# Sliding-window attention on eight cores: two rows of Wq asked for ahead of x, and Q of the first chunks in another order

## The edit

GpSimd asks for rows 0 and 1 of Wq before it waits for the first chunk of x, and for the other six after it. TensorE computes all eight rows of Q for chunks 0 and 1 before it transposes chunks 2 and 3, and then all eight rows of Q for these. The programs of VectorE, ScalarE and the load queue of x are unchanged.

```diff
             for c in (0, 1):
                 t_x("pj", c)
-            qk("Q", 0, four, range(4), arriving=True)
+            qk("Q", 0, four, range(6), arriving=True)
+            for g in four:
+                qk("Q", 0, [g], (6, 7), arriving=True)
             for c in (2, 3):
                 t_x("wide", c)
-            qk("Q", 1, four, range(4), "wide", arriving=True)
-            for kc in (4, 5):
-                qk("Q", 0, four, [kc], arriving=True)
-                qk("Q", 1, four, [kc], arriving=True)
-            for s in range(2):
-                for g in four:
-                    qk("Q", s, [g], (6, 7), arriving=True)
+            qk("Q", 1, four, range(4), "wide")
+            for g in four:
+                qk("Q", 1, [g], range(4, 8))
             qk("K", 0, four, range(4), arriving=True)
...
+            load_w("q", wq, wq_h, range(2))
             p.wait_ge(x_in[0], 16)
-            load_w("q", wq, wq_h, range(8))
+            load_w("q", wq, wq_h, range(2, 8))
             load_w("k", wk, wk_h, range(8))
             load_w("v", wv, wv_h, range(8))
```

## What the kernel has to compute

```python
xn = layernorm(x)                                   # x: [16, 2048, 1024]
q, k, v = xn @ Wq.T, xn @ Wk.T, xn @ Wv.T           # 16 heads of 64
scores = q . k / sqrt(64)                           # chunks of 128 queries: own and previous chunk of keys
attn = softmax(where(band, scores, -inf))           # the 128 keys up to the query's own position
s = (attn @ v) @ Wo.T
q_lhs = int8(round(xn / lhs_scale)); q_rhs = int8(round(rhs / rhs_scale))
g = silu((q_lhs @ q_rhs) * lhs_scale * rhs_scale)
x = x + s * g
```

## Where the time went without the edit

| | |
|---|---|
| time, median of 3 runs | 760.46 us (676.7 to 800.43) |
| profiled execution | 677.69 us, span 676.2 us on its slowest core |
| TensorE busy | 647.1 us, 96% of the span |
| VectorE, ScalarE, GpSimd busy | 442.3, 345.9, 187.3 us |
| chain that ended last | TensorE 93%, DMA 2%, issue 2%, VectorE 2% |
| transfers of wq, median from issue to landing | 12.7 us |

### Its profile

One profiled execution on the slowest core, in us unless ns is written; L12 is line 12 of the kernel. 1 busy time (PEld: TensorE's weight loads), 2 busy tenths in 40 slices (PEclk: granted clock), 3 DMA queues, 4 the chain that ended last, 5 costly groups with the idle time before them and its releaser, 6 DMA issues.

```text
span 676.2 us, 16975 instructions; the slowest of 8 cores (673.0 to 676.2 us)
## 1 busy us (share of the span) xinstructions
PE 647.1 (96%) x5698; PEld 418.8 (62%) x5764; DVE 442.3 (65%) x943; ACT 345.9 (51%) x480; POOL 187.3 (28%) x277
## 2 busy tenths in 40 slices
PE   2999899999999999999999999999999999999996
PEld 1784476566666666666666666666666666666653
DVE  5447557766666676666667666766766676654476
ACT  3435876355555455555544554555455555544441
POOL 6101580323223332222222222223322322311132
PEclk9999999999999999999999999999999999999999
DMA  8998379555666553546564454656443567542045
GB/s 196 171 193 259 79 85 209 102 98 124 140 141 142 130 97 91 113 134 142 141 135 65 115 131 122 141 141 143 122 75 102 125 142 141 111 126 52 31 124 171
DMA packets 109091, 86.20 MB, mean 127 GB/s; under 512 B 91088, under 2 KB 91600, under 8 KB 109008
## 3 DMA queue, kind: packets, MB, share of 16 engines
q1 hardware_dynamic: 103968, 76.56, 48.6%
q0 software_dynamic: 4608, 8.39, 8.7%
q10 hardware_dynamic: 432, 0.16, 0.1%
HBM read 54.69 MB, written 16.78 MB: 106 GB/s over the span
## 4 chain that ended last, share of the span: by engine, by line
PE 93%; DMA 2%; issue 2%; DVE 2%; ACT 1%; POOL 0%; DVEq 0%; ACTq 0%; POOLq 0%
PE pj L207 46%; PE pj L201 31%; PE psc L284 5%; PE pj L304 3%; PE pj L305 2%; PE psc L201 2%; DMA wq<-wqt 2%; PE psc L207 1%; PE pj L160 1%; PE psc L273 1%; DMA xs<-x 1%; PE pj L254 0%; ACT xnt L787 0%; POOL xr L997 0%; DVE zz L528 0%
## 5 line engine op out<-in xcount | busy, mean ns | idle before, releaser
L997 POOL TENSOR_TENSOR xr<-tt,xr 128x512 f32<-128x512 f32 x63 | 92.1, 1464 | 325.4 <-DVE tt L540 325.3
L825 ACT ACTIVATE ee<-psc 128x1024 bf16<-128x1024 f32 (+1 forms) x128 | 121.2, 1003 | 6.7 <-PE psc L284 6.2
L201 PE MATMUL pj<-xnt,wq 128*128 128x256 bf16 x960 | 116.1, 277 | 3.0 <-DMA wq<-wqt 3.0
L207 PE MATMUL pj<-wo,aot 128*128 128x512 bf16 x474 | 112.4, 379 | 4.2 <-issue 1.4
L207 PE MATMUL pj<-qrhs,qlt 128*128 128x512 bf16 x481 | 113.9, 379 | 1.8
L207 PE MATMUL pj<-wv,xnt 128*128 128x512 bf16 x477 | 112.9, 379 | 1.5 <-ACT xnt L787 0.7
L201 PE MATMUL pj<-xnt,wk 128*128 128x256 bf16 x960 | 112.0, 273 | 0.0
L201 PEld LDWEIGHTS pj<-xnt,wq 128*128 128x128 bf16 x960 | 94.2, 99 | 22.2 <-issue 4.2
L201 PEld LDWEIGHTS pj<-xnt,wk 128*128 128x128 bf16 x960 | 93.0, 98 | 16.8
L517 DVE RECIPROCAL sm<-pj 128x4 f32<-128x4 f32 x128 | 22.6, 177 | 113.0 <-PE pj L305 112.7
L809 ACT CAST vv<-pj 128x512 bf16<-128x512 f32 x60 | 35.0, 593 | 96.4 <-PE pj L207 96.4
(11 more groups left out here) (104 smaller groups left out, 674.1 us busy)
## 6 DMA issues: line engine op xcount, KB each, us to landing
xs<-x SPq DMA_DIRECT2D x32, 512.0 KB, 6.5
xr<-x SPq DMA_DIRECT2D x32, 512.0 KB, 5.2
y<-xr SPq DMA_DIRECT2D x31, 512.0 KB, 5.0
wq<-wqt POOLq DMA_DIRECT2D x8, 256.0 KB, 12.7
wk<-wkt POOLq DMA_DIRECT2D x8, 256.0 KB, 20.7
wv<-wvt POOLq DMA_DIRECT2D x8, 256.0 KB, 32.8
wo<-wot POOLq DMA_DIRECT2D x8, 256.0 KB, 10.6
gg<-rhst SPq DMA_DIRECT2D x3, 512.0 KB, 5.0
```

Source lines behind the costliest of these rows:

```text
L201: ins = t.matmul(p[:, m * 256:(m + 1) * 256], w[:, o:o + 128], xnt[s % 2][:, kc * 256:(kc + 1) * 256], start=(kc == 0 and m == 0), stop=(k ...
L207: return t.matmul(p, src[:, off + kc * step:off + kc * step + 128], w[:, kc * 1024 + h * 512:kc * 1024 + (h + 1) * 512], start=(kc == 0), ...
L825: a.activation(o, i, AF.Exp, scale=0.125).then_inc(exped, 1)
L997: p.tensor_tensor(r, tt[h], r, ALU.add).then_inc(added, 1)
```

## Expected

TensorE was taken as bound in the first 36 us by Wq's rows and its own matmuls; 1.9 us and about 1 us, given as about +2.5 us in all, led to 680.0 us against 677.69 us, range 676.5 to 684.0.

## Timing with the edit

New time over old: 1.0103, so slower.

The changed kernel took 684.52 us (median of 6 runs, 683.36 to 760.32), the kernel before 677.92 us. The ratio is 1.0103 with a 95% interval of 1.009 to 1.0115: slower by about 7.0 us. The profiled execution took 684.51 us, span 683.0 us; the median span of its cores is 680.8 us on one die and 680.9 us on the other, against 674.7 and 674.2 us before. (In some executions of either kernel the cores of a die ran slower throughout; that is where medians such as 760.46 us come from, and the ratios leave these out.)

The account below looks back on a forecast made before the run.

Parts of the forecast that it names:

- Its two terms, 1.9 and about 1 us: At the start of K: 1.9 us later behind the eighth row of Wq, about 1 us waiting for PSUM banks.
- the early rows bring nothing: First 36 us: two rows asked for earlier remove some 3 us of waits, but this cannot be kept.
- the wait saved at the start: TensorE's waits for the first two rows of Wq, until 14.56 and 17.55 us; some 3 us would go.
- the eighth row sets the start of what follows: Eighth row of Wq lands near 26.4 us; all work of chunks 2 and 3 follows, K 1.9 us later.
- The forecast start of K, 37.1 us: 26.4 us, then 14 matmuls (1.5), transposes (1.3), wait for their copies (0.9), 64 matmuls of chunks 2 and 3 (7.0).
- The base: TensorE before the change: K taken to start at 35.24 us, from which the 1.9 us delay was counted.
- the second cost: Copies and VectorE's maximum some 5 us later delay ScalarE taking Q from PSUM; K may wait about 1 us for banks.
- priced at 0.11 us each: TensorE behind the eighth row of Wq: 14 matmuls at 0.11 us each, 1.5 us in all.

## Afterwards

### Why the prediction was wrong

**The outcome and its cause.** The forecast was 680.0 us, 2.3 us above the profiled 677.69 us, in a range up to 684.0 us. Its two terms, 1.9 and about 1 us, make 2.9 us and were said to give about 2.5 us. Measured were 684.52 us, ratio 1.0103 (1.009 to 1.0115), some 7.0 us more. The main cause is that the transposes of chunks 2 and 3 were moved behind the eighth row of Wq: on core 0 they began at 27.02 us instead of 20.66 us. With them alone put back ahead of the last four rows, the rest of the change kept, the kernel took 679.02 us, ratio 1.0025, so 5.3 of the 7.0 us came back. The loss lies in the order alone (684.07 us with the new order and the rows asked for as before, against 676.91 us with the early rows and the old order).

**Where the 7 us are.** From ratios to the kernel before (677.1 to 677.3 us in these runs): with the late transposes but Q copied out early and TensorE's waits filled with dummy matmuls, the loss is 2.9 us; with the copies back in their place it is 6.1 us; with the waits unfilled too, which is the changed kernel, it is 7.0 us. So 2.9 us are work of TensorE that moved behind the eighth row, 3.2 us the chain of copies, and about 0.9 us the clock. The last has overlapping intervals (1.0075 to 1.0105 against 1.009 to 1.0115) and is an estimate. Of the 2.9 us the transposes and the wait for their copies are about 1.9 us (1.06 and 0.86 us on core 0); the dummy matmuls may add a little to it. The 1.9 us and the chain's 3.2 us together are near the 5.3 us that came back with the transposes.

**Right: the early rows bring nothing.** It was said that the wait saved at the start cannot be kept, since the eighth row comes no earlier. With the early rows alone the ratio was 0.9991 (0.9981 to 1.0001). In the new order the eighth row released TensorE at 24.84 to 26.49 us over the eight cores, and at 24.58 to 26.18 us with all rows asked for behind x.

**Right in kind, 1 us short: the eighth row sets the start of what follows.** It was forecast near 26.4 us and came within that span. Its term was 1.9 us and measured 2.9 us. The forecast start of K, 37.1 us, was near: with the chain of copies and the clock out of the way K began at 35.19 to 37.02 us over the cores. The base was wrong: it was core 2, where K began at 35.24 us before, and the other seven had begun at 31.88 to 33.99 us. From the middle of the cores to the middle K began 3.0 us later (33.0 to 36.0 us). What set core 2 back is known in part: its second row of Wq came late (17.55 us), and its next 24 matmuls took 5.28 us, where core 3 took 4.02 us.

**Wrong: the second cost, "about 1 us", was the larger one, 3.2 us.** The forecast followed the late transposes through VectorE's first maximum to ScalarE, which copies Q of chunks 0 and 1 out of PSUM behind a scaling, and put 1 us on K's wait for it; that wait was 0.80 us and shorter stops. It left out VectorE's own copies: this engine copies Q of chunks 2 and 3 only behind the third and the fourth of its maxima, and K needs those banks as well. From the copies of chunks 2 and 3 to the last copy of Q this chain took 15.7 us (23.33 to 39.02 us on core 2 before, 27.52 to 43.20 us on core 0 after), and before the change it ended some 0.4 us ahead of need, with no wait of TensorE in the profile to betray it. Moved by 6.4 us, it made K wait 1.39 and 0.22 us for VectorE on core 0. Two kernels that both had TensorE's waits for rows filled, and differed only in when Q is copied out, took 683.03 and 679.89 us: 3.1 us. The Trainium skill (TensorE: Matmul & The Clock Gate, "Architectural detail: the array is 16× 32×32, not 1× 128×128") calls the queues of ScalarE and VectorE strictly first in, first out. The trace agrees: on core 0 the matmuls of Q ended at 36.09 us, and their banks stood full until 38.64 us, because a maximum queued ahead of their copies was not done.

**Missing: the clock, about 0.9 us.** The matmuls were priced at 0.11 us each, the full pace. On core 7 TensorE stopped four times for a row between 20 and 26.3 us, and its granted clock was 0.55 and 0.50 in the next two stretches of 5 us: 14 matmuls took 3.15 us where core 0 took 1.69 us, and the 64 of Q 8.95 instead of 7.15 us. The Trainium skill (TensorE: Matmul & The Clock Gate, "What's actually happening") gives 1.2 and 2.4 GHz as the levels of the clock gate, and the measured 0.50 and 1.00 are these. In the changed kernel most of this hides behind the wait for banks: there, filling the waits gave 0.9 us by the ratios (683.03 us with the waits filled). Where the banks came free early, nothing hid it, and filling the waits took the time from 683.02 to 679.89 us (2.6 us by the ratios).

### What to carry to other kernels

An order of matmuls also sets when the other engines begin. Before a small step that feeds them, here 1 us of transposes, is moved behind a transfer, follow its result through each engine's fixed order to the next buffer that must come free, and compare the end with the need; a chain with 0.4 us to spare showed no wait in the profile. Work that needs no more than what has landed belongs in the waits for transfers, and a kernel whose time is that of its slowest core should be priced on several cores, not on the one that the page shows.

### What the runs showed of the hardware

- Waits of 0.2 to 1.6 us for a row, one behind the other, were enough for the clock of some cores to fall to half for 3 to 10 us, while others with like waits kept it: in the profiled executions 1 core of the changed kernel, 2 of 8 with the rows asked for as before, 4 of 8 with the transposes put back. Which cores it hits is not explained by these runs. Filling the waits with 28 dummy matmuls kept every core at a granted clock of 0.998 or more in all five runs and made a kernel 3.1 us faster.
- VectorE's first instruction on x began anywhere between 4.60 and 6.96 us on the eight cores of one execution without, and between 4.81 and 7.18 us with 1 MB of weights (in f32) asked for at the same time.
- At the start of the program the profile records a granted clock of 1.00, but 24 matmuls took 5.28 us on core 2 of the kernel before, 0.22 us each, as in stretches recorded at 0.50. A recorded clock of 1.00 there is not proof of full pace; the duration of a matmul is the check.
